# Routing lists of a routed attention layer: ScalarE copies the odd rows' value parts into a contiguous tile, TensorE reads the even rows' where they lie

## What was changed

A pair of tiles `r_row_what` is added. For each odd row ScalarE copies the row's 16 x 88 values out of `r_what` into one of them, tile by tile and contiguous, and TensorE waits for that copy and reads its moving operand there; for even rows it reads `r_what` as before. ScalarE makes the copy for row r + 3 before it drains the bank of the even row r. The weights' rounding, before in rows 0, 1, 2 and 3, is now ahead of the loop and in rows 1, 3 and 5.

```diff
@@ -1789,6 +1789,7 @@
         total_no = sb("r_total_no", [P, ROWS, HI])
         in_block = sb("r_in_block", [P, HI, COLS], BF16)
         what = sb("r_what", [P, PARTS, HI, COLS], BF16)
+        row_what = [sb(f"r_row_what{i}", [P, NCH, PARTS, HI], BF16) for i in range(2)]
         one_hot = [sb(f"r_one_hot{i}", [P, P, NCH], BF16) for i in range(2)]
         steps_wide = sb("r_steps_wide", [P, P, NCH], BF16)
         column_b = sb("r_column_b", [P, COLS], BF16)
@@ -1797,7 +1798,7 @@
         ps_list = [ps(f"r_ps_list{i}", [P, 512]) for i in range(4)]
 
 
-        wide_made = sem("r_wide_made")
+        wide_made, odd_gathered = sem("r_wide_made"), sem("r_odd_gathered")
         made, what_made, dve, hot_made, list_made, list_kept = (
             sem("r_" + n) for n in "made what_made dve hot_made list_made list_kept".split())
         steps = keep["steps"]
@@ -1818,23 +1819,40 @@
 
             @block.tensor
             def _(pe):
+                def what_of(row, t):
+                    return what[:, :, :, row * NCH + t] if row % 2 == 0 else row_what[row // 2 % 2][:, t, :, :]
+
                 pe.wait_ge(what_made, 1)
                 for row in range(ROWS):
                     pe.wait_ge(hot_made, row + 1)
+                    if row % 2 == 1:
+                        pe.wait_ge(odd_gathered, row // 2 + 1)
                     if row >= 4:
                         pe.wait_ge(list_kept, row - 3)
                     for t in range(NCH):
                         last = nc.tensor.matmul(ps_list[row % 4][:, 0:PARTS * HI], one_hot[row % 2][:, :, t],
-                                                what[:, :, :, row * NCH + t], start=(t == 0), stop=(t == NCH - 1))
+                                                what_of(row, t), start=(t == 0), stop=(t == NCH - 1))
                     last.then_inc(list_made, 1)
 
             @block.scalar
             def _(act):
                 nc.scalar.activation(column_b[:, :], column, ACT.Identity).then_inc(wide_made, 1)
                 nc.scalar.activation(steps_wide[:, :, :], spread(steps[:, 0:P], [1, P], [0, NCH]), ACT.Identity).then_inc(wide_made, 1)
+                def gather_odd(row):
+                    if row >= 4:
+                        act.wait_ge(list_made, row - 3)
+                    nc.scalar.activation(row_what[row // 2 % 2][:, :, :, :],
+                                         what[:, :, :, row * NCH:(row + 1) * NCH].rearrange("p m h t -> p t m h"),
+                                         ACT.Identity).then_inc(odd_gathered, 1)
+
+                round_weights(act, 0)
+                act.wait_ge(what_made, 1)
+                gather_odd(1)
                 for row in range(ROWS):
-                    if row < KC:
-                        round_weights(act, row)
+                    if row in (1, 3, 5):
+                        round_weights(act, row // 2 + 1)
+                    if row % 2 == 0 and row + 3 < ROWS:
+                        gather_odd(row + 3)
                     act.wait_ge(list_made, row + 1)
                     nc.scalar.activation(listed[:, row, :, :].rearrange("p w h -> p (w h)"),
                                          ps_list[row % 4][:, 0:PARTS * HI], ACT.Identity).then_inc(list_kept, 1)
```

## The program it belongs to

```python
x = x + ssm(layernorm(x))                      # 8 sequences x 2048 tokens x 512
...
sel_scores, sel_idx = jax.lax.top_k(scores, num_tokens)   # 512 for queries, 1024 for keys
xq, xkv = x[batch_idx, iq], x[batch_idx, ikv]
routed_out = heavy_attn(xq, xkv, skv, rms_g, w_q, w_kv, null_kv, w_out) * sq[..., None]
out = out.at[batch_idx, iq].set(routed_out)
return light + out
```

## The kernel as it stood

| | before |
|---|---|
| median of three runs | 4454.83 us |
| profiled execution's own time | 4455.5 us |
| its span in the profile | 4453.8 us |
| TensorE busy (share of the span) | 4171.2 us (94%) |
| VectorE busy | 2893.4 us (65%) |
| ScalarE busy | 1847.9 us (41%) |
| mean granted TensorE clock | 0.96 of full speed |
| routing matmuls, first to last start | 2878.9 to 2919.6 us |

### One profiled run, no edit

How to read it: one execution, slowest core, us unless ns; L and a number is a source line. 1 busy time by engine, 2 the same in 40 slices (tenths; PEclk the granted TensorE clock), 3 DMA queues, 4 the chain that set the end, 5 groups by cost and what they waited for, 6 DMA issues and landing times. The chain is left out here.

```text
span 4453.8 us, 94287 instructions
## 1 busy us (share of the span) xinstructions
PE 4171.2 (94%) x37152; PEld 3497.8 (79%) x37152; DVE 2893.4 (65%) x5096; ACT 1847.9 (41%) x4838; POOL 876.3 (20%) x661
## 2 busy tenths in 40 slices
PE   5788879999999999999999999689999999999999
PEld 5777757888888888788888888577777777787777
DVE  9888867767666676755555676746464564655645
ACT  7433323434344434334444333225444353443534
POOL 0222102222222222222222222210110101101001
PEclk9999879999999999999999999879999999999999
DMA  8589742222222222212112111220220202202010
GB/s 310 161 234 230 208 142 81 90 85 86 82 91 86 84 93 80 65 58 68 59 58 68 58 60 51 84 57 6 53 47 15 54 8 51 43 20 53 11 41 13
DMA packets 341403, 361.13 MB, mean 81 GB/s; under 512 B 23104, under 2 KB 237376, under 8 KB 340928
## 3 DMA queue, kind: packets, MB, share of 16 engines
q1 hardware_dynamic: 262592, 287.52, 21.5%
q0 software_dynamic: 12288, 33.56, 3.6%
q10 hardware_dynamic: 66048, 33.56, 2.8%
HBM read 228.21 MB, written 76.02 MB: 68 GB/s over the span
## 5 line engine op out<-in xcount | busy, mean ns | idle before, releaser
L1683 POOL TENSOR_TENSOR l_prob<-l_prob,l_inv 128x768 f32<-128x768 f32 x256 | 389.6, 1543 | 1695.9 <-DVE l_inv L1640 1695.9
L1234 ACT ACTIVATE l_prob<-l_ps_s,l_neg_max 128x192 f32<-128x192 f32 x1024 | 419.8, 442 | 7.5 <-DVE l_neg_max L1616 7.3
L2294 DVE TENSOR_REDUCE h_neg_max<-h_ps_s 128x1 f32<-128x1024 f32 x256 | 312.6, 1221 | 165.9 <-PE h_ps_s L2080 163.4
L2215 ACT ACTIVATE h_prob<-h_ps_s,h_neg_max 128x1024 f32<-128x1024 f32 x256 | 285.3, 1114 | 293.4 <-DVE h_neg_max L2297 293.4
L1616 DVE TENSOR_REDUCE l_neg_max<-l_ps_s 128x4 f32<-128x768 f32 x256 | 233.0, 951 | 238.7 <-PE l_ps_s L1003 219.6
L2092 PE MATMUL h_ps_t<-ident,h_prob 128*128 128x128 f32 x2048 | 272.7, 276 | 14.3 <-ACT h_prob L2215 13.8
L2092 PEld LDWEIGHTS h_ps_t<-ident,h_prob 128*128 128x128 f32 x2048 | 228.3, 140 | 62.5 <-issue 27.7
L2104 PEld LDWEIGHTS h_ps_o<-h_probs_t,ahead_then_values 128*64 128x64 f32 x4096 | 220.9, 137 | 43.2 <-issue 39.2
L2351 DVE COPY h_probs_t<-h_ps_t 128x512 f32<-128x512 f32 x256 | 176.7, 690 | 118.1 <-PE h_ps_t L2092 114.5
L2104 PE MATMUL h_ps_o<-h_probs_t,ahead_then_values 128*64 128x128 f32 x4096 | 251.8, 276 | 0.0
L1234 ACT ACTIVATION_READ_ACCUMULATOR l_prob<-l_ps_s,l_neg_max 128x1 f32 x1024 | 235.3, 230 | 0.0
(11 more groups left out here) (385 smaller groups left out, 11139.8 us busy)
## 6 DMA issues: line engine op xcount, KB each, us to landing
toep_back<-taps_padded ACTq DMA_DIRECT2D x32, 1024.0 KB, 10.5
x<-xg SPq DMA_DIRECT2D x64, 512.0 KB, 8.4
l_xin<-x SPq DMA_DIRECT2D x128, 256.0 KB, 3.3
l_xres<-x SPq DMA_DIRECT2D x128, 256.0 KB, 3.1
l_val_side<-l_val SPq DMA_DIRECT2D x256, 128.0 KB, 3.1
out_dram<-l_res SPq DMA_DIRECT2D x128, 256.0 KB, 2.0
ahead_then_values<-x SPq DMA_DIRECT2D x126, 256.0 KB, 3.1
xin<-in_L_attn_x_dram SPq DMA_DIRECT2D x32, 768.0 KB, 6.4
```

The source lines that it names most:

```text
L1234: last = nc.scalar.activation(prob[t % 2][:, h, pair, :], ps_s[:, h, pair, BOTH], ACT.Exp, bias=neg_max[:, t % 2, h, pair:pair + 1], accum ...
L1683: nc.gpsimd.tensor_tensor(mine, mine, spread(inv[:, t % 2, h, :], [1, PAIRS], [0, WIN + P]), ALU.mult).then_inc(p_normed, 1)
L2215: nc.scalar.activation(prob[i % 2][:, :].rearrange("p (a k) -> p a k", a=2), ps_s[i % 2][:, :, :], ACT.Exp, bias=neg_max[:, qt % 2, h:h + ...
L2294: nc.vector.tensor_reduce(at, ps_s[i % 2][:, :, :].rearrange("p a k -> p (a k)"), AX_X, ALU.max, negate=True).then_inc(max_step, 1)
```

## On the chip

Change in run time: -0.17%.

| | before | after |
|---|---|---|
| median of 17 runs each | 4453.74 us (4446.7 to 4460.72) | 4444.79 us (4437.34 to 4454.13) |
| ratio, 95% interval | | 0.9983 (0.9975 to 0.9992) |
| profiled execution's own time | 4455.5 us | 4437.34 us |
| its span | 4453.8 us | 4435.6 us |
| TensorE / VectorE / ScalarE busy | 4171.2 / 2893.4 / 1847.9 us | 4154.6 / 2894.8 / 1867.3 us |

The median fell by 8.95 us, 0.20%. The ratio of 0.9983, which is taken over all the runs, is 7.6 us or 0.17%, with an interval of 3.6 to 11.1 us. It is 6.94 us shorter.

A forecast was written before the change was run, and what follows sets the result against it. The prediction took TensorE to bound the routing stage, with ScalarE and VectorE waiting. Saving 35 ns on each of 128 odd-row matmuls took 4.5 us off the path, with nothing outside the stage changing: 4450 us, between 4442 and 4457 us.

The forecast's parts named there:

- 35 ns per odd matmul: TensorE's odd-row routing matmuls: likeliest saving from removing 512-byte steps, 4.5 us off the path over 128 matmuls.
- The lower guess: Odd-row matmuls: if steps were all the cost above the 146 ns weight load, 14 ns each would go, 1.8 us.
- the other 87 ns: Each routing matmul's time beyond 73 ns of streaming: the operand's 512-byte steps, the stationary load, or both.
- just hidden: VectorE in the routing stage: 4.5 us for two rows, beside row pairs of about 4.5 us after the change.
- the prediction's upper guess: Odd-row matmuls: if successive loads overlap, they may fall to some 100 to 110 ns; 128 x 55 ns is 7 us.
- 1.74 us: ScalarE's estimated time per copy of 1408 elements, from 245 ns for 88 elements and 724 ns for 512.
- Its strongest way to a slower kernel: ScalarE copies at 3.5 us: three row pairs with rounding take 6.0 us, not 5.1, others gain nothing; about 4458 us.
- the prediction had 4.2: ScalarE's us per two rows: copy, two drains (0.5 us) and at most one quarter of the rounding (2.0 us).
- The case that had been given 0.81: Whole kernel: time after the change within 0.2% of the time before, chance 0.81.
- Even the best case is about 0.2%: Whole kernel: nothing before or behind the routing stage changes, and the stage is 0.9% of the time.

## Afterwards

### Why the prediction was right, and which term was mis-sized

**The cause, in one sentence.** TensorE reads the odd rows' 88 values from neighbouring addresses in place of addresses 512 bytes apart, which takes a row of 16 matmuls from 2.5 to 1.3 us and, with waits for VectorE that the shorter rows bring out, the routing stage from 41.05 to 34.11 us, out of a kernel of 4454 us. The whole kernel went from 4453.74 to 4444.79 us, a ratio of 0.9983 (0.9975 to 0.9992); 6.94 us of the stage lie in the interval of 3.6 to 11.1 us. With everything of the change in place except that TensorE read the old tile, the stage took 41.01 us and the kernel as long as before (1.0004, 0.9995 to 1.0013).

**What bounds the stage.** The prediction said TensorE, since both other engines wait for it and the matmuls follow each other without a gap. That was right, and it is why a change in the operand's layout was worth anything at all.

**What a contiguous operand gives.** The prediction took 35 ns per odd matmul, a guess between 14 ns (if the weight load's 146 ns bound each matmul) and 55 ns. This term was mis-sized: 6.94 us / 128 = 54 ns were kept, and the full price of the step is larger still. With four one-hot tiles, which take away most waits, a pair of rows took 3.69 us against 5.10 before, so the step cost 1.41 us / 16 = 88 ns per odd matmul (1.33 us came off the odd row itself, 2.55 to 1.22, and 0.08 us off the even one, 2.55 to 2.47). The lower guess failed because the duration of a weight load in the profile is not its share of the pace: the odd rows' loads are recorded as 163 ns long, and with four one-hot tiles, where nothing holds them up, an odd row is over 1.22 us after it began, 76 ns for each of 16 loads and their matmuls. That is 91 cycles of 1.2 GHz for 88 columns. The prediction had put 73 of a matmul's 160 ns to the streaming of its columns and left open whether the other 87 ns went to the steps, the load or both; nearly all of them were the steps.

**Where the rest of it went.** The prediction had VectorE "just hidden", 4.5 us of work beside a pair of rows of 4.5 us. It is not hidden, because TensorE's own pair is shorter than that, 3.7 us. VectorE's 4.38 us (two one-hots and three low parts) set the pace of the second half, and with only two one-hot tiles TensorE waits 0.33 us per pair in the first. Eight pairs at 88 ns per odd matmul would be 11.3 us. The waits for VectorE in the changed kernel, four of 0.33 us and four of 0.80, are 4.5 us, which leaves 6.8; 6.9 came, and four tiles in place of two brought the stage to 30.90 us, 10.2 us under before. The last 1.1 us fit the 1.26 us that TensorE waited for ScalarE's copies in that kernel. So it was luck that the prediction's upper guess, 55 ns per odd matmul and 7 us, met the 54 ns and 6.94 us that were kept: the price of the steps was higher than it allowed for, and waits that it did not expect took the rest.

**What the copies cost.** The prediction put one at 1.74 us, from two shapes whose input is read neighbour by neighbour. It took 2.72 us; where ScalarE could read runs of at least four neighbours the same 1408 elements took 1.37 us, so the term left out was the step in ScalarE's own reads. Its strongest way to a slower kernel assumed 3.5 us, and that the row pairs with rounding would then overrun. That danger was real: a pair of rows with rounding cost ScalarE 4.7 to 4.8 us (the prediction had 4.2) where TensorE took 4.06, ScalarE was busy for all of the first half (16.27 of 16.27 us), and with the rounding put back in the first four rows TensorE stood waiting for two copies, 2.0 and 1.1 us, and the stage took 35.94 us. But the spread rounding, and copies that run up to three rows ahead, kept it off the path.

**Why steps cost.** A kernel whose odd rows had steps of 16, 8, 4, 2 and 1 elements of 2 bytes took 2.65, 2.58, 1.50, 1.31 and 1.21 us per row (the last after a wait, which by itself makes a row 0.1 us shorter), and about 2.5 us at 256. The full price is paid at 16, 32 and 512 bytes from one value to the next, and not at 8 or less. A reason is given by the Trainium skill in "SBUF — State Buffer", section "Door 1: The DMA port swizzle": the memory has lines of 16 bytes, and two or more accesses per line are wanted for full bandwidth. The cliff between 8 and 16 bytes fits it; with two values per line the runs show not quite full speed, 1.50 us against 1.31. That the line is the mechanism is not shown: steps between 8 and 16 bytes, which would tell a line of 16 bytes from a smaller piece, were not tried.

**Clock.** The granted clock was 0.50, 1.2 GHz, before and after, through the whole stage. TensorE had stood idle for 19.5 us ahead of the stage in both. Behind it the clock stayed at 0.50 for about 17 us in both kernels, and in the 14 us after that it was 0.91 before and 0.95 after the change, so the shorter stage lost nothing to the clock there.

**The forecast of the size.** Predicted were 4450 us (4442 to 4457), 4.8 us under the time of before as it was known then; measured were 4444.79, 8.95 us under by the medians and 7.6 by the ratio. The case that had been given 0.81, within 0.2%, came, but near its edge: the ratio is 0.17%, the medians give 0.20%, and the interval reaches 0.25%. "Even the best case is about 0.2%" held: the four-tile kernel, with 10.2 us off the stage, is at 0.23% by the stage and at 0.18% by the runs. The stage's share, 41 us of 4454, bounds it only at 0.9%; that it came so close to 0.2% is partly luck, since the size behind it was the 55 ns per matmul, and 88 ns without any wait would be 11.3 us, 0.25%.

### What to carry to other kernels

Look at the innermost step of every operand in bytes: on TensorE's moving operand a step of 16, 32 or 512 bytes about doubled the time per matmul here, one of 8 bytes cost 15% per row and one of 4 bytes nothing that could be seen; on ScalarE's input a step of 512 bytes about doubled the time, and other steps were not tried. A copy on an engine with idle time buys that back, but it reads with the same steps, so cost it at the slow price (2.7 us, not 1.4), and copy in short runs of neighbours where the reader can live with a small step. When the bounding engine gets faster by a third, add up the work of each other engine per round and the depth of the buffers between them first, because the next limit is there; and where the program makes an engine wait for another's operation and it starts just after that one ended, time after time (0.07 us here), take that for its wait, whatever releaser the profile names.

### What the runs showed of the hardware that was not expected

A copy that reads runs of two neighbours of 2 bytes, 512 bytes apart, took 1.49 us for 1408 elements, against 1.37 us in runs of four or more and 2.56 to 2.89 us one by one, over all kernels: two neighbours already buy nearly all of it. The layout in which the values of a matmul stand two or four elements apart (1.31 and 1.50 us per row) makes the copy about half as long, and the matmuls no longer than the contiguous one at two apart and 15% longer at four. No kernel that used it for all odd rows was run. The one-hot, the stationary operand, is read in steps of 32 bytes in every kernel here, and still a load and its matmul of 88 contiguous columns followed each other every 76 ns, 91 cycles of 1.2 GHz; whether its steps cost anything when the columns are fewer was not tried.
